# The carried part of a state-space block: decay multiplied into C and added by TensorE, against decay multiplied and added behind it

## The diff under test

TensorE no longer writes the carried part to pw, to be multiplied by the decay and added to the diagonal part by VectorE and GpSimd. ScalarE writes the exponentials of the decay over all 128 state rows for each head (CTs, two buffers: the old e2, and one that lies over the second half of y_hi); GpSimd multiplies C into them (`c_decayed`); TensorE multiplies S, one head at a time, by that and adds it onto the diagonal part in pd. `y_carried` on VectorE and `summed` on GpSimd are gone. The recurrence is a copy and eight steps, each of one sequence and one head, with the PSUM operand added in the same instruction. `y_direct` waits for the carried part. GpSimd fetches `a_col` for the next tile early (`columns`), and does the low part of the x weights ahead of the gating of the tile before.

```diff
@@ PE @@
             def diag(n):
...
-                                      start=True, stop=True)
+                                      start=(c % CPB == 0), stop=False)
             def off(n):
-                e.wait_ge(rec, done(5 * (n + 1)))
+                e.wait_ge(rec, done(NST * (n + 1)))
+                e.wait_ge(cts_ok, done(n + 1))
                 for b in range(BATCH):
                     for c in range(NST):
-                        t = (b * CPB + c + 1) * P
-                        mm = e.matmul(pw_st[:, b, c, :], S[:, b, c, :], CT[:, t:t + P], start=True, stop=True)
+                        t = b * CPB + c + 1
+                        for h in range(HPT):
+                            mm = e.matmul(pd[h * HD:(h + 1) * HD, t, :], S[:, b, c, h * HD:(h + 1) * HD], CTs[h][:, t, :],
+                                          start=False, stop=(c == NST - 1))
                 mm.then_inc(pe_off, 1)
@@ ACT @@
-            def decay_start(n):
-                e.wait_ge(e2_free, done(n))
+            def decay_start(n, q=None):
+                e.wait_ge(pe_off, done(n))
+                if q is not None:
+                    e.wait_ge(pe_out, done(q))
+                    e.wait_ge(ysum_ok, done(q))
                 for h in range(HPT):
-                    d = slice(h * HD, (h + 1) * HD)
-                    a = e.activation(e2[d, :, :].rearrange("p (b c) n -> p b (c n)", b=BATCH)[:, :, P:LEN],
-                                     Ab[d, h, :].rearrange("p (b t) -> p b t", b=BATCH)[:, :, P:LEN], ACT.Exp)
+                    a = e.activation(CTs[h][:, :, :].rearrange("p (b c) n -> p b (c n)", b=BATCH)[:, :, P:LEN],
+                                     Ab[:, h, :].rearrange("p (b t) -> p b t", b=BATCH)[:, :, P:LEN], ACT.Exp)
@@ DVE, recur(n) @@
+                e.tensor_copy(S[:, :, 0, :], pw_st[:, :, 0, :]).then_inc(rec, 1)
                 e.wait_ge(dec_ok, done(n + 1))
-                decayed(1, pw_st[:, :, 0, :])
-                e.tensor_copy(S[:, :, 0, :], pw_st[:, :, 0, :]).then_inc(rec, 1)
-                e.wait_ge(rec, done(5 * n + 1))
-                e.tensor_tensor(S[:, :, 1, :], S[:, :, 1, :], pw_st[:, :, 1, :], ALU.add).then_inc(rec, 1)
-                e.wait_ge(rec, done(5 * n + 3))
-                decayed(2, S[:, :, 1, :])
-                e.wait_ge(rec, done(5 * n + 4))
-                e.tensor_tensor(S[:, :, 2, :], S[:, :, 2, :], pw_st[:, :, 2, :], ALU.add).then_inc(rec, 1)
+                for c in range(1, NST):
+                    e.wait_ge(rec, done(NST * n + c))
+                    for b in range(BATCH):
+                        for h in range(HPT):
+                            d = slice(h * HD, (h + 1) * HD)
+                            i = e.scalar_tensor_tensor(S[:, b, c, d], S[:, b, c - 1, d], dec[:, b * CPB + c, h:h + 1],
+                                                       pw_st[:, b, c, d], ALU.mult, ALU.add)
+                    i.then_inc(rec, 1)
             def y_direct(n):
-                e.wait_ge(pe_diag, done(n + 1))
+                e.wait_ge(pe_off, done(n + 1))
                 e.wait_ge(y_ok, done(n))
@@ DVE, tiles of a group @@
                     recur(n)
+                    silu_z(n + 1, j)
                     y_direct(n)
-                    silu_z(n + 1, j)
                     silu_x(m, n + 1)
-                    y_carried(n)
@@ POOL @@
+            def columns(n):
+                e.wait_ge(l_relu, done(n))
+                e.wait_ge(wexp_ok, done(n))
+                e.tensor_copy(a_col[:, :, :], a_tok[:, :, ds(n * HPT, HPT)]).then_inc(acol_ok, 1)
+            def c_decayed(n, g):
+                e.wait_ge(e2_ok, done(n + 1))
+                e.wait_ge(c_ok, done(g + 1))
+                for h in range(HPT):
+                    ev = CTs[h][:, :, :].rearrange("p (b c) n -> p b (c n)", b=BATCH)[:, :, P:LEN]
+                    i = e.tensor_tensor(ev, ev, CT[:, :].rearrange("p (b t) -> p b t", b=BATCH)[:, :, P:LEN], ALU.mult)
+                i.then_inc(cts_ok, 1)
                 low_z(m0 + 2)
                 x_decayed(e, n0)
-                def tile(j, decayed=True):
+                columns(n0 + 1)
+                c_decayed(n0, g)
+                low_x(m0 + 3)
+                def tile(j, end=False):
                     m, n = m0 + 1 + j, n0 + j
-                    low_x(m + 1)
                     exponents(n)
                     low_z(m + 1)
                     low_o(n - 1, j - 1)
-                    summed(n - 1)
-                    if decayed:
+                    if not end:
                         x_decayed(e, n)
+                        columns(n + 1)
+                    c_decayed(n, g)
+                    if not end:
+                        low_x(m + 2)
                     gated(n - 1, j - 1)
```

More of the change, by code:

```diff
@@ L118, in build @@
         y = sb("y", [P, TPG, TOK], stack=mix)
+        carry = ExitStack()
+        sb("y_hi_0", [P, TPG, P], F32R, stack=carry)
+        CTs1 = sb("CTs1", [P, CH, P], stack=carry)
+        carry.close()
         y_hi = sb("y_hi", [P, 2, TPG, P], F32R, stack=mix)
@@ L156, in build @@
         pw = ctx.enter_context(nc.psum_tensor("pw", [P, CH, P], F32))
+        CTs = (e2, CTs1)
         pw_st = pw[:, 0:BATCH * NST, :].rearrange("p (b c) n -> p b c n", b=BATCH)
@@ L229, in build @@
         y_diag = sem("y_diag_written")
-        e2_off = sem("carried_part_ready")
         ylo_ok = sem("y_lo_ready")
@@ L243, in build @@
         wexp_ok = sem("state_decay_exponent_ready")
-        y_add = sem("y_summed")
         y_ok = sem("y_gated")
-        e2_free = sem("e2_free")
+        cts_ok = sem("C_decayed_ready")
         rstd_ok = sem("rstd_ready")
@@ L573, in group @@
                 e.wait_ge(ms_ok, done(g * CH))
-                e.wait_ge(e2_off, done(n0))
+                e.wait_ge(rec, done(NST * n0))
                 e.wait_ge(dt_cp, done(4))
@@ L589, in wait_turn @@
                     e.wait_ge(g_ok, done(g + 1))
-                    e.wait_ge(e2_off, done(n0 + k))
+                    e.wait_ge(rec, done(NST * (n0 + k)))
                 with e.Fori(1, TPG) as j:
@@ L624, in group @@
                 e.wait_ge(wo_lo_ok, done(n + 1))
-                e.wait_ge(e2_off, done(n + 1))
                 e.wait_ge(y_diag, done(n + 1))
@@ L748, in tanh_c @@
                 e.wait_ge(tapsc, done(3 * (g + 1)))
-                e.wait_ge(pe_off, done(g * TPG))
+                e.wait_ge(cts_ok, done(g * TPG))
+                e.wait_ge(pe_g, done(g))
                 e.activation(CT[:, :], u[:, :], ACT.Tanh).then_inc(th_c, 1)
@@ L769, in decay_exps @@
             def decay_exps(n):
-                e.wait_ge(rec, done(5 * n))
+                e.wait_ge(rec, done(NST * n))
                 e.activation(dec[:, :, :], Ab[:, :, P - 1::P].rearrange("p h c -> p c h"), ACT.Exp).then_inc(dec_ok, 1)
@@ L913, in group @@
                     tanh_x(m + 1, (g + 1) * CH - 1)
-                    decay_start(n)
+                    decay_start(n, (g + 1) * CH)
             with e.Fori(0, GROUPS - 1) as g:
@@ L970, in _ @@
             for s in (h_lo_ok, wdt_lo_ok, par_ok, sp, dt_cp, taps, tapsc, x_ok, c_ok, z_ok, btok_ok, g_ok, xs_ok, rec,
-                      gl_ok, y_diag, e2_off, ylo_ok, ylo_early, m_blo, m_flo, ysum_ok, ms_ok, acc_ok, ln_st, ln_mv, ln_ve, ln_ok, m_xlo, m_m1, m_m3,
+                      gl_ok, y_diag, ylo_ok, ylo_early, m_blo, m_flo, ysum_ok, ms_ok, acc_ok, ln_st, ln_mv, ln_ve, ln_ok, m_xlo, m_m1, m_m3,
                       m_m2, m_si, m_g, m_glo, m_r):
@@ L1058, in y_direct @@
                                        ALU.mult, ALU.add).then_inc(y_diag, 1)
[L1060 to L1065, removed]
-            def gate_last(n):
[L1069 to L1073, removed]
+            def gate_last(n):
+                e.wait_ge(y_diag, done(n + 1))
                 e.tensor_tensor(y[:, TPG - 1, :], y[:, TPG - 1, :], yt[:, :], ALU.mult).then_inc(y_ok, 1)
@@ L1244, in group @@
                     silu_x(m, n + 1)
-                y_carried(n)
                 gate_last(n)
                 if not last:
+                    e.wait_ge(x_ok, done(m + 1))
                     prepare_early(g)
@@ L1273, in group @@
                         norm1(c - 1)
-                if not last:
-                    e.wait_ge(ysum_ok, done((g + 1) * CH))
-                    e.sem_inc(e2_free, 1)
                 if last:
@@ L1360, in _ @@
         def _(e):
-            for s in (c_half, wx_lo_ok, wz_lo_ok, wo_lo_ok, xsd_ok, acol_ok, wexp_ok, y_add, y_ok, e2_free, rstd_ok, ln_r, m_lo1,
+            for s in (c_half, wx_lo_ok, wz_lo_ok, wo_lo_ok, xsd_ok, acol_ok, wexp_ok, y_ok, cts_ok, rstd_ok, ln_r, m_lo1,
                       m_lo3, m_lo2, m_z):
@@ L1381, in low_o @@
                                 ALU.subtract).then_inc(wo_lo_ok, 1)
+            def columns(n):
+                e.wait_ge(l_relu, done(n))
+                e.wait_ge(wexp_ok, done(n))
```

(12 more changed lines are left out.)

## The program it belongs to

```python
# 128 heads of 64 in 8 groups, state 128, 2 sequences of 512 tokens
x, B, C = silu(conv(...))                      # B, C: one for each group of 16 heads
A_cumsum = cumsum(A * dt)                      # within a chunk of tokens
L = exp(segment_sum(A * dt))
Y_diag = einsum('bhcij,bcjhd->bcihd', (C @ B.T) * L, x * dt)
states = einsum('bckhn,bhck,bckhd->bchdn', B, exp(A_cumsum[..., -1:] - A_cumsum), x * dt)
states = ...                                   # S[c] = decay[c] * S[c - 1] + states[c]
Y_off  = einsum('bckhn,bchdn,bhck->bckhd', C, states, exp(A_cumsum))
y = (Y_diag + Y_off + D * x) * silu(gate)
y = y * rsqrt(mean(y * y over a group) + eps) * norm_w
h = layernorm(h + y @ out_proj_w.T)            # then a feed-forward block with LoRA, and a second layernorm
```

## The kernel as it stood

| | us |
|---|---|
| time, median of 3 | 1818.46 |
| the profiled execution, its own time | 1820.41 |
| the profiled execution, its span | 1818.6 |
| busy: TensorE | 1763.6 (97%) |
| busy: VectorE | 1392.7 (77%) |
| busy: ScalarE | 1127.5 (62%) |
| busy: GpSimd | 721.1 (40%) |
| granted TensorE clock, mean | 0.991 of full speed |
| TensorE waited for VectorE's sums of squares (`ysum`), in all, 18 times | 13.3 |

### One profiled run, no edit

How to read it: one execution, slowest core, us unless ns; L and a number is a source line. 1 busy time by engine, 2 the same in 40 slices (tenths; PEclk the granted TensorE clock), 3 DMA queues, 4 the chain that set the end, 5 groups by cost and what they waited for, 6 DMA issues and landing times.

```text
span 1818.6 us, 32926 instructions
## 1 busy us (share of the span) xinstructions
PE 1763.6 (97%) x10359; PEld 1480.6 (81%) x10359; DVE 1392.7 (77%) x1503; ACT 1127.5 (62%) x2125; POOL 721.1 (40%) x696
## 2 busy tenths in 40 slices
PE   6999999999999999999999999999999999799998
PEld 5788788888888888878887888888887887678877
DVE  7788868886888778886888688877888688874444
ACT  3788638873788368854887388827885488332221
POOL 1356225541555136512662156414661356323310
PEclk8999999999999999999999999999999999899999
DMA  4233113220232022301331133202330233102201
GB/s 161 97 117 103 42 37 118 103 76 25 90 121 98 6 83 107 121 17 52 110 115 58 35 98 105 97 6 96 112 104 22 71 100 107 45 16 81 78 19 41
DMA packets 58054, 140.42 MB, mean 77 GB/s; under 512 B 7120, under 2 KB 18672, under 8 KB 49840
## 3 DMA queue, kind: packets, MB, share of 16 engines
q1 hardware_dynamic: 58032, 140.13, 23.1%
HBM read 137.49 MB, written 2.62 MB: 77 GB/s over the span
## 4 chain that ended last, share of the span: by engine, by line
PE 75%; issue 11%; DVE 8%; POOL 4%; ACT 1%; SPq 0%; DMA 0%; DVEq 0%; POOLq 0%; ACTq 0%
PE pz L433 7%; PE pz L435 7%; PE pz L434 7%; PE px L433 7%; PE px L435 7%; PE px L434 7%; PE pd L510 6%; PE pw L520 4%; PE pw L499 4%; PE pd L533 4%; PE pd L535 4%; PE pd L534 4%; PE pw L490 3%; DVE ysum L1093 2%; DVE u L982 1%
## 5 line engine op out<-in xcount | busy, mean ns | idle before, releaser
L765 ACT ACTIVATE L<-Ab,a_col 128x128 f32<-128x128 f32 x1024 | 306.9, 388 | 13.4 <-POOL a_col L1385 5.8
L982 DVE SCALAR_TENSOR_TENSOR u<-px,convx,u 128x1022 f32<-128x1022 f32 (+2 forms) x216 | 276.1, 1278 | 26.0 <-DVE u L982 10.0
L433 PE MATMUL pz<-hT_hi,wz_hi 128*128 128x512 f32 (+1 forms) x664 | 272.6, 410 | 0.9 <-DVE u L982 0.9
L433 PE MATMUL px<-hT_hi,wx_hi 128*128 128x512 f32 (+1 forms) x664 | 268.0, 404 | 0.4 <-DVE u L982 0.4
L435 PE MATMUL px<-hT_hi,wx_lo 128*128 128x512 f32 (+1 forms) x664 | 261.5, 394 | 0.0
L435 PE MATMUL pz<-hT_hi,wz_lo 128*128 128x512 f32 (+1 forms) x664 | 260.9, 393 | 0.0
L434 PE MATMUL pz<-hT_lo,wz_hi 128*128 128x512 f32 (+1 forms) x664 | 259.7, 391 | 0.0
L434 PE MATMUL px<-hT_lo,wx_hi 128*128 128x512 f32 (+1 forms) x664 | 259.5, 391 | 0.0
L1018 DVE TENSOR_TENSOR L<-L,G 128x1024 f32<-128x1024 f32 x128 | 168.5, 1355 | 89.8 <-ACT L L777 89.8
L533 PE MATMUL pd<-wo_hi,y_hi 128*128 128x512 f32 x512 | 205.0, 400 | 4.1 <-DVE y_lo L1081 4.1
L294 POOL TENSOR_TENSOR xsd<-xs,w_st 128x384 f32<-128x384 f32 x126 | 102.2, 832 | 252.8 <-DVE xs L1024 252.8
(11 more groups left out here) (166 smaller groups left out, 3649.5 us busy)
## 6 DMA issues: line engine op xcount, KB each, us to landing
Ab<-acum_scr SPq DMA_DIRECT2D x64, 1024.0 KB, 4.6
wx_raw<-in_wpair SPq DMA_DIRECT2D x73, 256.0 KB, 3.0
wz_raw<-in_wpair SPq DMA_DIRECT2D x73, 256.0 KB, 3.1
wo_raw<-in_wo SPq DMA_DIRECT2D x64, 256.0 KB, 2.6
wx_raw<-in_w1T SPq DMA_DIRECT2D x10, 256.0 KB, 2.9
wz_raw<-in_w3T SPq DMA_DIRECT2D x10, 256.0 KB, 2.9
wo_raw<-in_w2T SPq DMA_DIRECT2D x10, 256.0 KB, 2.9
y<-in_hT SPq DMA_DIRECT2D x4, 512.0 KB, 5.9
```

The source lines that it names most:

```text
L433: e.matmul(ps[0:rows, b, :], w_hi[:, k, 0:rows], hT_hi[:, k, t], start=(k == 0), stop=False)
L765: a = e.activation(L[:, h, c, :], Ab[:, h, c * P:(c + 1) * P], ACT.Relu, bias=a_col[:, c, h:h + 1], scale=-1.0)
L982: e.scalar_tensor_tensor(u3[:, :, back:LEN], ps[:, :, 0:LEN - back], w(TAPS - 1 - back), u3[:, :, back:LEN], ALU.mult, ALU.add).then_inc(s ...
```

## Timing with the edit

The edit cost 0.58% of the run time.

| | before | after |
|---|---|---|
| time, median | 1819.92 us (1818.12 to 1820.98, 5 runs) | 1831.46 us (1827.01 to 1832.87, 5 runs) |
| profiled execution, span | 1818.6 us | 1829.6 us |
| busy TensorE / VectorE / ScalarE / GpSimd | 1763.6 / 1392.7 / 1127.5 / 721.1 us | 1762.8 / 1388.3 / 1115.9 / 842.7 us |
| granted TensorE clock, mean | 0.991 | 0.988 |

The kernel became slower: ratio 1.0058, 95% interval 1.0045 to 1.0071, which is 8 to 13 us. TensorE has the same work as before, and GpSimd has 121.6 us more. The time before is the median of five runs here, three of which gave the 1818.46 us that the prediction started from.

The account below looks back on a forecast made before the run. The prediction took TensorE, 97% busy, to bound the kernel. From 1818.5 us, seven group ends at 1.9 us add 13 and the last tile returns about 1: about 1830 us, range 1816 to 1845.

Parts of the forecast that it names:

- TensorE's work stays the same, and inside a group it runs without a gap: TensorE within a group: one tile every 16.68 us without waiting; the half-column carried part changes nothing to -0.1 us a tile.
- The recurrence as a copy and eight small steps ends about 0.2 us later, still hidden: Recurrence in each tile: ends near 709.4 instead of 709.19, probably hidden, as TensorE took up the carried matmuls at 709.68.
- The gating ends about 5 us later: GpSimd's gating, behind two multiplications of C (1.86 us each) and one split (1.30 us): ends near 778.9 instead of 773.75.
- At a group's end ScalarE's early copy of the gated tiles waits for the gating, the exponents end late, and VectorE's sums come 1.8 us later: Group's end: exponents of L end near 784.8 instead of 782.05; VectorE's second sum of squares reaches waiting TensorE 1.8 us later.
- Seven group ends at 1.9 us give +13, less 1: Whole kernel: delay at seven group ends adds 13 us, shorter gating of the last tile returns about 1, net +12 us.
- The last tile gives back about 1, and no loss in the last group: Last tile: its shorter gating gives back about 1 us; the sum counts only seven group ends as loss.
- That the time would end faster if VectorE's freed time outweighed ScalarE's delay: Group ends: VectorE, freed of 1.9 us of additions, brings sums earlier, halving TensorE's 13.3 us waits: 1811 us; faster 0.15.

## Looking back

### Why the prediction was right in its total and wrong in its split

The main cause, outright: GpSimd now multiplies C into the decay, two operations of 1.84 us for each tile, ahead of the gating. With these multiplications all but left out, and the rest of the change in place, the kernel took 1804.52 us; with them it takes 1831.46, and the kernel before took 1819.92. By these medians they cost 27 us, and the rest of the change is worth 15 us. Some 4 of the 27 may be clock and not the multiplications: two of the five runs of the change took 1827 us at a granted clock of 0.993, three took 1831 to 1833 at 0.988 to 0.989. The 1830 us that were predicted came out, but partly by luck: two larger terms and one that was not seen stand behind them.

- *TensorE's work stays the same, and inside a group it runs without a gap.* Right. TensorE is busy for 1762.8 us against 1763.6, the carried part in half columns takes 1.5 us, and a tile takes 16.64 us against 16.68.
- *The recurrence as a copy and eight small steps ends about 0.2 us later, still hidden.* Right. It ends 1.62 us after the diagonal matmuls begin, where it ended 1.41 us after, and the carried weights follow 0.07 us behind it. In the whole kernel TensorE waited for it once, for 0.4 us.
- *The gating ends about 5 us later.* Right. Counted from the diagonal matmuls it ends 4.70 us later (5.15 were predicted).
- *At a group's end ScalarE's early copy of the gated tiles waits for the gating, the exponents end late, and VectorE's sums come 1.8 us later.* The mechanism was right, and the term was too large. VectorE's sum of squares of the first chunk of tokens starts 1.11 us later. The gating came 0.45 us earlier than reckoned, and so ScalarE's exponents of L ended at 784.21 on the scale of the kernel before, and not at 784.8. With the copy put behind the exponents alone, the kernel took 1824.77 us and the period of a group fell from 196.01 to 195.33.
- *Seven group ends at 1.9 us give +13, less 1.* This is the step that failed, and its 1.9 is itself above the 1.8 of the working. Groups 1 to 7 lost 6.6 us in all, 0.89 us each in the period, the time from one group's first scale of the tokens (the root of the mean square) to the next one's (196.01 us against 195.12). That is a balance of larger terms. With the multiplications all but left out, the period is 193.70 us: they cost 2.3 us in each group, and the rest of the change gains 1.4. The rows of a group's end show what the gain is made of, counted from the diagonal matmuls: VectorE's elementwise sum starts 1.31 us later than before, since it now waits for the carried part; the two additions that VectorE no longer does save 1.97; and its product xT (of thx and u), which took 1.81 us before with a GpSimd operation over its first part, takes 1.22 with none over it. The sum of squares then starts 1.25 us earlier than before. Of the 2.3 us that the multiplications cost, 0.68 is ScalarE's order. Another 0.95 is VectorE's product xT, which took 2.15 us instead of 1.22 beside a GpSimd operation; with that operation moved aside as well, the kernel took 1818.28 us and the period was 194.38. The last 0.68 is what is left between 194.38 and 193.70. The trace of that kernel shows the elementwise sum still waiting for the gating: it starts 4.15 us after the diagonal matmuls, against 3.43 with the multiplications all but left out. These 0.72 us fit, but no run took that wait away by itself.
- *The last tile gives back about 1, and no loss in the last group.* No run shows that 1 us as a term; the last group lost 5.6 us, and 1.2 came back behind it, where before some output matmuls took 0.63 us instead of 0.39. Its last tile has no projection to hide behind, and there GpSimd's multiplications and gating lay over VectorE's products. xT (2.09 us against 1.22), the decayed x (3.81 against 2.92) and the product of L and G (5.57 against 3.42) all grew, by 3.9 us together; the diagonal matmuls of this tile began 5.0 us later than before, counted from those of the tile ahead. TensorE stood idle longer (5.16 us against 4.27 ahead of the matmuls that form the states, 2.56 against 0.42 ahead of the diagonal part) and then ran at a lower clock: the granted clock was 0.50 of full speed from 1560 to 1570 us, so 1.2 GHz of 2.4, where before it was 0.83 in the corresponding stretch from 1553 to 1563. That clock does not follow from these waits alone. With ScalarE's copy behind the exponents in groups 1 to 7, and the last tile as it was, TensorE idled as long there (5.24 and 2.57 us), but the clock from 1556 to 1566 us, the corresponding stretch, was 0.68 and the diagonal matmuls took 2.68 us instead of 3.68. So about 1 us of the last group's loss can come and go. With the gating put ahead in this one tile, the product of L and G took 3.42 us and the diagonal matmuls began 2.1 us earlier; the time of 1826.92 us is not clearly apart from 1831.46, since the runs of the change reach down to 1827.01.
- *That the time would end faster if VectorE's freed time outweighed ScalarE's delay.* It did not, but it was close. In a group the gain of 1.4 us is larger than the loss to ScalarE's order (0.68). The other two terms turned it: xT beside a GpSimd operation (0.95) and what is left (0.68), neither of which the prediction named. With ScalarE's order and xT put right together, the kernel took 1818.28 us, not to be told apart from the kernel before.

### What to carry to other kernels

Before work is moved to an engine that is "only 40% busy", look up which operations of its neighbour it will then lie over, and not only whether its own results come in time: here one 1.3 us GpSimd operation on top of one VectorE operation cost 6.5 us over seven group ends. Look at the places where the bound engine has nothing to fill its waits (ends of groups, the last tile) by themselves; in the loop the same overlap cost nothing (xT at 2.15 us, and a tile still at 16.64). When a prediction's total comes out right, check its terms: here a gain of some 15 us and a cost of some 27 lay under a net of 12. And when a gain or a loss is read from one profile, look at the granted clock of the same stretch in other runs first.

### What the runs showed of the hardware

- A GpSimd operation that reads SBUF holds up a VectorE operation with two SBUF inputs. The product xT took 2.15 us in most tiles of the kernel after (median of 72: 2147 ns, against 1219 before; the shortest is 1215 in both). At a group's end it was recorded from 783.01 to 785.16 while GpSimd ran from 782.77 to 784.08: it ended 1.08 us after GpSimd did, close to its whole time alone (1.22). In the kernel before, at the same place, it took 1.81 us and also ended 1.08 us after GpSimd did. The elementwise sum, which has its second input in PSUM, took 1.28 us with GpSimd beside it and without. The Trainium skill, in "SBUF — State Buffer", section "Who interferes with whom", says that a VectorE instruction with two SBUF inputs contends with a GpSimd instruction that reads SBUF, for an exclusive lock, and that one with at most one SBUF input, outside the 2-port perf modes, does not contend; these traces agree, with the 2.15 us of xT and the 1.28 us of the elementwise sum.
- It goes the other way too. In the run with the multiplications all but left out, a GpSimd product of 128x4 elements took 1.11 us beside VectorE's product of L and G, and 0.21 us inside the groups:

```profile
1539.91 2.35 DVE L1026 TENSOR_TENSOR L<-L,G 128x1024 f32<-128x1024 f32 x2
```
```profile
1540.08 1.11 POOL L1384 TENSOR_TENSOR e<-e,CT 128x4 f32<-128x4 f32 x1 [7.08 <-ACT CTs L791]
```

- Eight steps on 128x64 elements (multiply by a scalar of each partition, add a PSUM operand) took 1.75 us together, 0.22 us each, about half of one operation on 128x256 (0.42 us).
- The same matmuls cost more in the last tile, where TensorE waits and the granted clock is lower: the 32 records of the diagonal part took 1.97 us in the loop and 2.68 to 3.68 us there. The same order of work with waits of the same length gave 3.68 us in one run and 2.68 in another, with a granted clock of 0.50 and 0.68 in the ten us around them.
